# Mamba states of two steps interleaved in SBUF, and the second half of a feed-forward moved into the scan

### What is the reference?

```python
def _geglu_ff(x, Wp, bp, Wf, bf):          # end of layer 1, FF = 1024
    h = x @ Wp + bp
    a, gate = jnp.split(h, 2, axis=-1)
    return a * jax.nn.gelu(gate, approximate=False) @ Wf + bf
...
def mamba_block(x, ip_w, cw, cb, xp_w, dtp_w, dtp_b, A_log, Dp, op_w):   # layer 2, DI = 512, DS = 16
    xi, z = jnp.split(jnp.einsum('bsd,ed->bse', x, ip_w), 2, axis=-1)
    ...                                    # xi: convolution of 4 taps, silu
    dt, Bm, Cm = jnp.split(jnp.einsum('bse,fe->bsf', xi, xp_w), [DR_, DR_ + DS_], axis=-1)
    dt = jax.nn.softplus(jnp.einsum('bsr,er->bse', dt, dtp_w) + dtp_b)
    dA = jnp.exp(dt[..., None] * -jnp.exp(A_log))
    dBu = dt[..., None] * Bm[:, :, None, :] * xi[..., None]
    def step(h, t):
        da, dbu, c = t
        h = da * h + dbu
        return (h, jnp.einsum('bes,bs->be', h, c))
    ...
    y = (ys + xi * Dp) * jax.nn.silu(z)
    return jnp.einsum('bse,de->bsd', y, op_w)
```

### What was edited?

Feed-forward of layer 1: all gate products come first, for all 512 tokens, then the up and down products for the first 192 tokens only. The up and down products of the other 320 tokens are done in the Mamba block, five of the eight up products in the prelude, the rest in the first 18 places of item 0. For this the weights, the normed tokens and the hidden tensor lie in a tensor that outlives block `a` (`through`), in whose space the Mamba states and other buffers lie later.

Prelude: the weights and vectors of the first Mamba layer are loaded during block `a`; the gate products (`z`) of item 0 move from the prelude into item 0; some table loads of ScalarE move or go; the product `u` of item 0 is VectorE's and no longer GpSimd's.

Interleaving: `hh` keeps the states of an even and an odd step element by element (every second element is one step's). A scan writes with a stride of two elements, a 128-token tile is read with that stride, and the 64-token tiles of both steps are 128 contiguous columns and are turned by one pass per feature tile, so that even partitions hold one step's tokens and odd ones the other's. The matrix that folds both (`fold`) and the scales by C (`bc`) follow this order.

```diff
                     sp.dma_start(wo2[:, :], w1b_in[:, W1B["o"]:W1B["p"]]).then_inc(w1b_loaded, 16)
                     sp.wait_ge(pe_done, pr.pe.at(f"{B - 1} l0 down 1"))
-                    sp.dma_start(region[:, 0:W1BN - W1B["p"]], w1b_in[:, W1B["p"]:W1BN]).then_inc(ff_loaded, 16)
+                    halves = w1b_in[:, W1B["p"]:W1B["f"]].rearrange("p (k c n) -> p c k n", k=2, c=2)
+                    sp.dma_start(gate_w, halves[:, 1, :, :]).then_inc(ff_loaded, 16)
+                    sp.dma_start(up_w, halves[:, 0, :, :]).then_inc(ff_loaded, 16)
+                    sp.dma_start(down_w, w1b_in[:, W1B["f"]:W1BN].rearrange("p (k n) -> p k n", k=8)).then_inc(ff_loaded, 16)
+                    sp.wait_ge(pe_done, pr.pe.at(f"{B - 1} o1 1"))
+                    sp.dma_start(base[:, 0:W2A], w2_in[0][:, 0:W2A]).then_inc(first_loaded, 16)
+                    sp.dma_start(va[:, 0, :], v2_in[0]).then_inc(first_loaded, 16)
...
                             for t in range(1, NT):
                                 values1(a, t)
                         if b is not None:
-                            pe.wait_ge(ff_loaded, 16)
-                            w = mat(region, 0, 2, 2 * FF)
-                            st.pe_pair(pe, [(f"{b} l1 gate 8", w[:, :, 8 * P:9 * P], pr.act),
-                                            (f"{b} l1 up 0", w[:, :, 0:P], pr.dve)], late_ln, ND, f"{b} n3")
-                            for j in range(1, 8):
-                                st.pe_linear(pe, f"{b} l1 gate", w, late_ln, 2, [8 + j], pr.act)
-                                st.pe_linear(pe, f"{b} l1 up", w, late_ln, 2, [j], pr.dve)
+                            pe.wait_ge(ff_loaded, 48)
+                            st.pe_pair(pe, [(f"{b} l1 gate {j}", gate_w[:, :, j * P:(j + 1) * P], pr.act) for j in range(2)],
+                                       late_ln, ND, f"{b} n3")
+                            st.pe_linear(pe, f"{b} l1 gate", gate_w, late_ln, 2, range(2, 8), pr.act)
+                            st.pe_linear(pe, f"{b} l1 up", up_w, late_ln, 2, range(8), pr.dve, EARLY)
                             pe.wait_ge(dve_done, pr.dve.at(f"{b} l1 up 7 out"))
-                            st.pe_linear(pe, f"{b} l1 down", mat(region, 4 * FF, 8, D), hid, 8, range(2), pr.dve)
+                            st.pe_linear(pe, f"{b} l1 down", down_w, hid, 8, range(2), pr.dve, EARLY)
...
                                 values1(a, t)
                         if b is not None:
                             for j in range(8):
-                                act.wait_ge(pe_done, pr.pe.at(f"{b} l1 gate {8 + j}"))
-                                if j >= 3:
-                                    act.wait_ge(dve_done, pr.dve.at(f"{b} l1 up {j - 3} out"))
-                                nc.scalar.activation(st.pr[:, j % 3, :], st.full(f"{b} l1 gate {8 + j}"), ACT.Gelu,
+                                act.wait_ge(pe_done, pr.pe.at(f"{b} l1 gate {j}"))
+                                nc.scalar.activation(hid[:, j, :], st.full(f"{b} l1 gate {j}"), ACT.Gelu,
                                                      bias=vec("p", 16)[:, 8 + j:9 + j])\
-                                    .then_inc(act_done, pr.act.step(f"{b} l1 gate {8 + j} out"))
+                                    .then_inc(act_done, pr.act.step(f"{b} l1 gate {j} out"))
+                            nc.scalar.preload_act_table_set(EXP_AND_LN)
...
                             for j in range(8):
-                                dve.wait_ge(act_done, pr.act.at(f"{b} l1 gate {8 + j} out"))
+                                dve.wait_ge(act_done, pr.act.at(f"{b} l1 gate {j} out"))
                                 dve.wait_ge(pe_done, pr.pe.at(f"{b} l1 up {j}"))
-                                nc.vector.scalar_tensor_tensor(hid[:, j, :], st.full(f"{b} l1 up {j}"), vec("p", 16)[:, j:j + 1],
-                                                               st.pr[:, j % 3, :], ALU.add, ALU.mult)\
+                                nc.vector.scalar_tensor_tensor(hid[:, j, 0:EARLY], st.full(f"{b} l1 up {j}")[:, 0:EARLY],
+                                                               vec("p", 16)[:, j:j + 1], hid[:, j, 0:EARLY], ALU.add, ALU.mult)\
                                     .then_inc(dve_done, pr.dve.step(f"{b} l1 up {j} out"))
-                            st.dve_residual(dve, f"{b} l1 down", x_of(b), vec("f"))
+                            st.dve_residual(dve, f"{b} l1 down", x_of(b)[:, :, 0:EARLY], vec("f"), EARLY)
                         if a is not None:
                             st.dve_self(dve, f"{a} s1", plan1, q1)
...
+            UP_ALONE = (17, 20, 41, 53, 54)
+            UP_OUT_ALONE = (18, 25, 43, 58, 59)
+            UP_FIRST = (0, 1, 2)
+            UP_OUT_FIRST = (0, 2, 3)
+            DOWN_FIRST = (7, 11)
+            DOWN_OUT_FIRST = (13, 17)
+            Z_FIRST = (3, 4, 6, 7)
+            Z_TANH_FIRST = (5, 6, 7, 10)
+            ZS_FIRST = (5, 6, 8, 10)
+            SOFT_SET_ALONE, RATES_ALONE = 40, 26
...
+            def state_rows_of(g, n):
+                at = (DS * g + n) % HH
+                return hh[:, at // 2, at % 2, 0:NE * row(g)]
+            def state_of(g, n, e, t):
+                start = e * row(g) + seeded(g) + t * P
+                return state_rows_of(g, n)[:, start:start + rows_of(g, t)]
+            def both_states_of(g, n, e, t):
+                assert n % 2 == 1
+                at, start = (DS * g + n) % HH // 2, e * row(g) + seeded(g) + t * P
+                return through[:, 2 * (at * ROW + start):2 * (at * ROW + start + rows_of(g, t))]
...
                                      rows[g % 2][4 * c:4 * c + 4, 0:w].unsqueeze(0).to_broadcast([P, 4, w]))\
                             .then_inc(b_loaded[at % 2], 16)
-                    weights(0)
                     sp.dma_start(wb[:, :], w2_in[0][:, W2A:W2N]).then_inc(wb_loaded, 16)
...
                             pe.wait_ge(dve_done, pr.dve.at(f"{g} scan {n} {NE - 1}"))
                         if freed:
                             pe.wait_ge(*freed)
-                        r = rows_of(g, t)
-                        for half in range(2 if paired(g, t) else 1):
-                            m = n - 1 + half if paired(g, t) else n
-                            for e in range(NE):
-                                rows, state = s[half * r:(half + 1) * r, e * P:(e + 1) * P], part(hh, HH, g, m)[:, e, :]
-                                if half:
-                                    mm = nc.tensor.matmul(rows, state[:, tile(g, t)], ident, start=True, stop=True)
-                                else:
-                                    mm = nc.tensor.transpose(rows, state[:, tile(g, t)], ident)
+                        for e in range(NE):
+                            mm = nc.tensor.transpose(s[:, e * P:(e + 1) * P],
+                                                     (both_states_of if paired(g, t) else state_of)(g, n, e, t), ident)
...
                             product("v4", pr.act, "v4 out", [(cx[:, k, :], context_mat(1)[:, k, :]) for k in range(ND)],
                                     0, ND, D)
+                    def late_up(j):
+                        product(f"late up {j}", pr.dve, f"late up {j} out",
+                                [(up_w[:, k, j * P:(j + 1) * P], late_ln[:, k, EARLY:T]) for k in range(ND)], 0, ND, LATE)
+                    def first_item(q):
+                        for j, at in enumerate(UP_FIRST):
+                            if q == at:
+                                late_up(len(UP_ALONE) + j)
+                        for j, at in enumerate(Z_FIRST):
+                            if q == at:
+                                in_proj(0, NE + j)
+                        for j, at in enumerate(DOWN_FIRST):
+                            if at <= q < at + 4:
+                                if q == DOWN_FIRST[0]:
+                                    pe.wait_ge(dve_done, pr.dve.at(f"late up {FF // P - 1} out"))
+                                product(f"late down {j}", pr.dve, f"late h {j}",
+                                        [(down_w[:, k, j * P:(j + 1) * P], hidden[:, k, EARLY:T]) for k in range(FF // P)],
+                                        2 * (q - at), 2 * (q - at) + 2, LATE)
                     spare = TURNS
                     sides.lend(spare, None)
                     for q in alone:
+                        if q in UP_ALONE:
+                            late_up(UP_ALONE.index(q))
                         side(q, None, 0)
...
                             outputs(i, e)
+                            if g == 0:
+                                first_item(NE * n + e)
                             side(NE * n + e, *neighbours(g))
...
                             act.wait_ge(pe_done, pr.pe.at(f"{g} var"))
                             s = full(f"{g} var")[:, 0:w]
-                            nc.scalar.preload_act_table_set(EXP_AND_LN)
+                            if g:
```

(108 more changed lines are left out.)

91 lines of the change are left out of this document (51 added, 40 removed).

### What did one profiled run look like?

The page is one execution under the profiler, slowest core; times in us unless marked ns, Lnnn a source line. Parts: engine busy times, 40 slices in busy tenths (PEclk is TensorE's granted clock), DMA queues, the critical chain, the costliest instruction groups (busy, mean ns, idle before and its releaser), DMA issues. The chain is left out here.

```text
span 1124.9 us, 13798 instructions; the slowest of 8 cores (1113.7 to 1124.9 us)
## 1 busy us (share of the span) xinstructions
PE 939.2 (83%) x4628; PEld 632.2 (56%) x4628; DVE 689.3 (61%) x971; ACT 636.4 (57%) x1334; POOL 544.6 (48%) x541
## 2 busy tenths in 40 slices
PE   6888989988699776988789797988978977777867
PEld 4444445544434354676576675757757665565445
DVE  3512077862523118889788886788878788746641
ACT  1342354432303148969869687786887867625623
POOL 0200033430200039898858987578876789503410
PEclk9999999999989886989898997998989988878979
DMA  9402000000000222435534354353553424430000
GB/s 293 166 1 112 1 1 1 1 1 1 0 1 1 59 75 74 114 95 120 130 75 108 91 126 104 81 117 95 108 116 82 97 69 116 96 121 1 1 1 10
DMA packets 29014, 80.47 MB, mean 72 GB/s; under 512 B 2832, under 2 KB 19728, under 8 KB 27408
## 3 DMA queue, kind: packets, MB, share of 16 engines
q0 software_dynamic: 6912, 31.46, 14.3%
q1 hardware_dynamic: 22032, 48.13, 13.5%
HBM read 47.71 MB, written 0.41 MB: 43 GB/s over the span
## 5 line engine op out<-in xcount | busy, mean ns | idle before, releaser
L2349 POOL TENSOR_TENSOR m_db<-m_u,m_bb 128x1024 f32<-128x1024 f32 (+1 forms) x128 | 351.3, 2773 | 24.6 <-DVE m_hh L2268 24.2
L2268 DVE TENSOR_TENSOR_SCAN m_hh<-psum,m_db 128x512 f32<-128x512 f32 (+1 forms) x256 | 337.5, 1345 | 26.9 <-ACT psum L1993 17.2
L1993 ACT ACTIVATE psum<-m_dt,m_am 128x256 f32<-128x256 f32 (+1 forms) x512 | 238.1, 496 | 44.3 <-DVE m_hh L2268 42.2
L1907 PE MATMUL psum<-cst,m_hh 128*128 128x128 f32 (+1 forms) x1152 | 189.0, 303 | 81.0 <-DVE m_hh L2268 61.0
L1907 PEld LDWEIGHTS psum<-cst,m_hh 128*128 128x128 f32 (+1 forms) x1152 | 143.9, 151 | 132.5 <-DVE m_hh L2268 80.0
L837 POOL TENSOR_SCALAR a_pr<-a_pr,a_ri 128x512 f32<-128x512 f32 x64 | 43.5, 692 | 158.8 <-DVE a_ri L646 158.8
L2019 ACT ACTIVATE m_ys<-psum,m_bc 128x512 f32<-128x512 f32 x140 | 94.6, 676 | 32.3 <-PE psum L1905 16.4
L2282 DVE SCALAR_TENSOR_TENSOR m_yt<-psum,m_bc,m_yt 128x512 f32<-128x512 f32 x120 | 88.9, 741 | 29.5 <-PE psum L1907 28.5
L1764 PE MATMUL psum<-m_xn,k_shared 128*128 128x256 f32 (+1 forms) x256 | 87.8, 483 | 8.3 <-DVE m_xn L2226 6.8
L636 DVE TENSOR_REDUCE a_mx<-psum 128x2 f32<-128x1024 f32 x32 | 39.0, 1220 | 63.9 <-PE psum L586 63.9
L2379 POOL DMA_DIRECT2D m_y_acc<-m_ys x48 | 41.7, 870 | 69.8 <-ACT m_ys L2019 64.8
(11 more groups left out here) (307 smaller groups left out, 1593.3 us busy)
## 6 DMA issues: line engine op xcount, KB each, us to landing
m_y_acc<-m_ys POOLq DMA_DIRECT2D x24, 768.0 KB, 5.7
m_y_acc<-m_ys POOLq DMA_DIRECT2D x24, 512.0 KB, 4.6
m_bb<-b_rows SPq DMA_DIRECT2D x16, 640.0 KB, 4.5
m_bb<-b_rows SPq DMA_DIRECT2D x16, 512.0 KB, 4.6
k_shared<-w_in SPq DMA_DIRECT2D x4, 1376.0 KB, 7.8
a_w1a<-w1a_in SPq DMA_DIRECT2D x1, 4096.0 KB, 32.5
a_region<-w1b_in SPq DMA_DIRECT2D x1, 3072.0 KB, 10.0
a_slots<-w1b_in SPq DMA_DIRECT2D x1, 2048.0 KB, 15.4
```

Source lines behind the costliest of these rows:

```text
L1907: mm = nc.tensor.transpose(rows, state[:, tile(g, t)], ident)
L1993: nc.scalar.activation(decays(g, n, e), dt[:, g % 2, e, 0:row(g)], ACT.Exp, scale=am[:, layer_of(g) % 2, e * DS + n:e * DS + n + 1])\
L2268: nc.vector.tensor_tensor_scan(scan_part(hh, HH, g, n, es), scan_decays(g, n, e), scan_part(db, DB, g, n, es), 0.0, ALU.mult, ALU.add)\
L2349: nc.gpsimd.tensor_tensor(part(db, DB, g, n), us[:, g % 2, :, 0:w], bb[:, at % 2, n % 4, 0:w].unsqueeze(1).to_broadcast([P, NE, w]), ALU.m ...
```

### How fast was the old version?

| | before |
|---|---|
| time, median of 3 runs | 1127.05 us (1124.41 to 1127.51) |
| profiled execution, its own time | 1127.13 us |
| its span on the slowest core (cores 1113.7 to 1124.9) | 1124.9 us |
| dense block `a`: feed-forward of layer 1, first product to last result | 342.2 to 386.2 us |
| Mamba block: first load issued, first scan, last scan | 387.1, 425.1, 976.6 us |
| busy: PE, DVE, ACT, POOL | 83%, 61%, 57%, 48% |
| mean granted TensorE clock, full speed 1 | 0.918 |

### Did it help?

Run time went down by 2.9%.

| | before | changed |
|---|---|---|
| executions, us | 1122.53 to 1127.51 (4) | 1088.07, 1096.72, 1130.90 and 1131.65 (4, median 1113.81) |
| ratio changed / before | | 0.9707, 95% interval 0.9629 to 0.9785 |
| span of the profiled execution | 1124.9 us | 1086.1 us |

In two of the four executions of the changed kernel (1130.90 and 1131.65 us), and in single executions behind the ratios further down, the cores of one die, four of the eight, show a lower granted clock than the others; the ratios leave these executions out. Against 1125.7 us of before, 0.9707 is 33 us less, about 1093 us: the predicted direction, just inside the range, but further than the 21.5 us forecast.

A forecast was written before the change was run, and what follows sets the result against it. The prediction took gapless TensorE to bound the dense block, engines' mutual waits the prelude, and VectorE, ScalarE and GpSimd (94 to 95% busy) the odd items. 16 + 9.5 - 8 + 4 = 21.5 us gave 1106 us, range 1092 to 1120.

The forecast's parts named there:

- The feed-forward: End of the dense block, TensorE without gaps: up and down passes cut to 192 columns remove some 16 us.
- The prelude: Mamba block before the first scan, engines mostly waiting for each other: earlier loads, earlier taps and moved work save about 9.5 us.
- Weights and table loads earlier: Mamba prelude: the normalisation waits for a weight vector and a 1.28 us table load; having both early saves 4 us.
- Weight products for the convolution (its taps) earlier: Mamba prelude: the convolution starts some 2 us after its inputs because of its taps; earlier taps give 2 us.
- Gate products (`z`) put off, a table load moved and a faster product: Mamba prelude: gate products put off give 2 us, the softplus table and faster `u` 1 to 2 us.
- The give-back: Prelude and first item: about 16 us of moved TensorE work falls mostly into gaps, VectorE there nearly full; 8 us lost.
- The interleaving: Odd items: 41.4 us of second-half turns on TensorE go, but other engines are busy 94 to 95%; 4 us gained.
- The strongest way to the other side: Scans writing every second element, 256 of them each 0.2 us slower, cost 50 us: about 1155 us; chance of slower 0.08.

### Why was the prediction right in direction and 11 us short?

The prediction added four terms, 21.5 us in all, and came to 1106 us. The measured ratio is 0.9707 (0.9629 to 0.9785), 33 us less, about 1093 us; the two executions behind it, 1088.07 and 1096.72 us, stand on either side of 1092 us, the lower end of the predicted range (1092 to 1120).

**Main cause.** In the profiled executions three stages make the gain. The dense block ends 16.7 us earlier, since 64 of its passes on TensorE shrink from 512 to 192 columns (the 32 down passes from 14.0 to 5.47 us). The prelude, the preparation ahead of the first scan, shrinks by 10.9 us (38.4 to 27.5). The items behind item 0, the first one scanned, shrink by 13.7 us together, and item 0 takes 5.7 back. That the interleaving shortens the items shows when it alone is undone: the kernel then took 1102.75 us, ratio 0.9809, which is 11.5 us more, and 13.8 us more from the first scan to the last.

**The feed-forward, 16 us forecast: right, 16.7 us.** The passes, on an engine without gaps, shrink nearly with their columns: 0.171 us for 192 columns against 0.43 us for 512.

**The prelude, 9.5 us forecast, 10.9 measured: about right, in part by luck.** The prediction named four sources. With the moved up and down products left out these alone bring 38.4 to 30.4 us, 8.0, and by the marks of the traces (medians over the cores) they are these:

- Weights and table loads earlier, 4 us forecast: before, the Mamba block's input projection started 9.2 us after the block's start, 4.4 without the moved products, 4.1 in the changed kernel. This is right.
- Weight products for the convolution (its taps) earlier, 2 us forecast: alone they bring next to nothing. From the start of the input projection to the convolution it is 6.3 us before and 6.4 without the moved products. Before, the taps were ready at 402.30 us, but TensorE had its own projection to finish until 402.34 us. With the moved products it is 3.6 us.
- Gate products (`z`) put off, a table load moved and a faster product, 3 to 4 us forecast: from the convolution to the first scan 22.7 us before, 20.1 without the moved products, 19.9 in the changed kernel. How this divides was not separated.

The two rows of before (start, duration, in us), the taps' last part and the projection:

```profile
400.88 1.42 POOL L2405 TENSOR_SCALAR k_shared<-cst,m_va 128x128 f32<-128x128 f32 x4
396.11 6.23 PE L1764 MATMUL psum<-m_xn,k_shared 128*128 128x256 f32 x16 [4.74 <-DVE m_xn L2226]
```

The other 2.9 us were not forecast, and come from the moved products through TensorE's clock. Before, TensorE idled for 4.28 us ahead of the prelude's first product, and its granted clock was 0.50 of full speed, the lower of its two levels (1.2 and 2.4 GHz), from 388 to 401 us; without the moved products it was 0.50 from 371 to 381 us. With products in the gaps it is 1.00 from the block's start to the convolution. Busy us by engine, with the clock behind them, of before, of the run without the moved products (core 6 in both) and of the changed kernel (core 4):

```profile
core 6: us, PE busy (x) PEld busy (x) DVE busy (x) ACT busy (x) POOL busy (x), PEclk, DMA share, GB/s
388.00:401.00 13.00, 6.96 (x16) 5.03 (x17) 0.87 (x2) 5.39 (x9) 5.83 (x18) 0.50 0.73 225
371.00:381.00 10.00, 7.60 (x17) 5.58 (x18) 0.87 (x2) 3.52 (x9) 7.60 (x23) 0.50 0.46 146
369.40:377.20 7.80, 7.00 (x29) 5.37 (x30) 2.17 (x5) 4.12 (x9) 7.72 (x26) 1.00 0.64 185
```

Four passes of 256 columns took 2.07 us before and 1.03 us in the changed kernel, the projection's 16 passes 6.23 and 3.72 us. The Trainium skill, "TensorE: Matmul & The Clock Gate", Part 1, says that a gate passes half or all of the clock's pulses by how busy the engine has been. The trace agrees: 2.07 against 1.03 us for the same passes. The early taps were needed for this all the same: before, they ended 6.2 us after the projection's start, and a projection of 3.7 us would have waited for them.

**The give-back, 8 us forecast: mis-sized.** Item 0 grew by 5.7 us (57.8 to 63.5), and not because VectorE was full, as the prediction had it: in its first 20 us VectorE fell from 19.73 to 16.85 us, while TensorE rose to 18.84. The work was also more than the 16 us of TensorE counted for late and gate products together: the late ones alone, 64 passes of 320 columns, took 20.7 us. Of the 5.7 us, 3.4 stay when the late products are left out (item 0 61.2 us). They lie in the second of its 16 steps, 5.8 us against 2.3 before: there VectorE now forms the gates, and on the slowest core stands idle for 1.84 and 0.41 us until ScalarE, which waits for the moved gate products, has its part of them. The late products themselves cost 2.3 us in item 0 and give 2.9 us in the prelude by the clock: with them left out a single execution took 1087.37 us, with them 1088.07.

**The interleaving, 4 us forecast, 11.5 measured (13.8 in the traces): the step that failed most.** The prediction argued from busy shares in the middle of an odd item: TensorE 87%, the other engines 94 to 95%, so TensorE had slack and little of the 41.4 us of second-half passes lay on the path. (A turn is the pass that brings a tile of a state to tokens on the partitions; the second half of a pair of 64-token tiles took passes of its own, which the merge saves.) But a turn stands in TensorE's queue ahead of the next turn, for which VectorE's add to `y` waits. On the slowest core that wait was 28.5 us over the scan phase (first scan to last) before, 16.4 us with the merged pass, and 26.8 us with separate passes again; on the mean of the cores 24.1, 12.1 and 21.1 us. So VectorE waited for TensorE although TensorE was the less busy of the two. That the passes' place in the queue made the wait is read from these rows: no run moved the passes without removing them. ScalarE's wait before its scaling by C fell as well, from 32.3 to 17.5 us (33.3 with separate passes), and its share was not separated.

The even items gained too (5.6 us of the growth with the interleaving undone), mostly in their second step: it takes 6.0 to 7.1 us there, and 4.3 to 5.0 us in the changed kernel. That is where VectorE waits for the previous odd item's sums, which TensorE turns back: in items 2, 4 and 6 together that wait before the product with the gate is 18.7 us with separate passes and 14.3 in the changed kernel, on the mean of the cores. That this wait is the carrier is read from the traces and was not tried by itself.

**The strongest way to the other side, 1155 us by a slower scan: it did not come, but half of its cause was real.** The fear was that scans which write every second element, and weight loads which read such columns, are slower. The scan took 1344 ns with strided and with contiguous states. The weight loads of the turns took 208 against 153 ns, and with the strided layout but separate passes the kernel took 1114.61 us, 11.9 us more than with contiguous states (1102.75). So the interleaving is two effects: a merged pass worth about 22 to 24 us, and a layout that costs 12.

Another rival, that three moved places of the next item's preparation made the odd items faster, falls: with them put back the ratio was 0.9712, and the first three odd items stayed at 70.5 to 71.2 us.

### What carries over to other kernels?

Price a pass by what queues behind it on its engine: read the idle time before the consumer's instructions (here VectorE's add, 28.5 us of waiting for turns), not the busy shares of the stretch alone. When a merge needs another layout, time layout and merge apart, since one may eat half of the other. Work moved into the gaps of a stage whose engines mostly wait for each other can be nearly free, if the gaps let TensorE's clock fall: here it cost 2.3 us in one stage and gave 2.9 in another.

### What did the hardware show?

- Weight loads of float32 with a stride of two elements are slower: 208 ns mean against 153 ns for 1,024 loads of 128 columns, in two kernels that differ in the layout of the states alone, on the same chip; over all eight cores the shortest took 193 against 137 ns. The Trainium skill, "TensorE: Matmul & The Clock Gate", section "LDWEIGHTS (loading the stationary operand)", gives columns / 1.2 ns, an estimate of 107 ns for 128 columns. No load of 128 columns in the turns is that short, contiguous or not, and the measurement decides.
- The scan on VectorE writes every second float32 element at no cost: 1344 ns either way. The Trainium skill, "SBUF — State Buffer", section "Door 1: The DMA port swizzle", counts accesses to 16-byte lines and by that a stride of two float32 is free. The scan agrees; for the weight loads the measurement differs, and the measurement decides.
- Taking work off TensorE made the work that stayed slower: without the late products its granted clock in the prelude was 0.74, with them 0.94, and the input projection's 16 passes took 6.53 against 3.72 us.
